# Rows transposed two groups ahead, the first routing ahead of the third group, the queries loaded ahead of the zeros, and the relu sum written straight into the ring

## What was changed

Five things are moved. (1) Transposes, high and low halves run two groups ahead instead of one, the first batch is routed before the third group is transposed, and the picks of a later batch stand ahead of the low half of that group's values on VectorE. (2) The norm terms of tiles 4 to 15 come before the folding of the query and key weights on GpSimd, and VectorE folds the value weights; the small weights come in fewer loads, and the query and key weights come from SyncE's queue behind the rows. (3) SyncE loads the first queries ahead of the pads; the zeros have a tile of their own that is set at the start, [128, 128], read repeatedly by a broadcast. (4) The unit table is made after score step 2 instead of 4, the result rows at unit 6, and the register load of a unit stands ahead of the next unit's transposes. (5) The add of relu writes into the ring, the last sum works there in place, and one tanh buffer is left, free after the add. The scratch of the GpSimd DMAs goes from 1024 to 2048.

```diff
+        zeros = sb("zeros", [P, P], F32, ffn, "right")
...
-        def layer_norm_terms(engine, unit, step, part):
+        def layer_norm_terms(engine, unit, step, part, beside=None):
...
+                beside()
             for _ in range(3):
...
                     load_x(sp, 1)
                     load_x(sp, 2)
-                    sp.dma_start(ew0[:], expert_t[0:1, :].partition_broadcast(P)).then_inc(ew0_in, 16)
-                    sp.dma_start(ew[:, 1, :], expert_t[P:D, :]).then_inc(ew_in[1], 16)
-                    sp.dma_start(ew[0:1, 0, :], expert_b).then_inc(ew_in[0], 16)
-                    sp.dma_start(ew[1:113, 0, :], expert_t[1:113, :]).then_inc(ew_in[0], 16)
-                    sp.dma_start(ew[113:P, 0, :], expert_t[113:P, :]).then_inc(ew_in[0], 16)
+                    sp.dma_start(wq_sb[:], rows(wq)).then_inc(qk_in, 16)
+                    sp.dma_start(wk_sb[:], rows(wk)).then_inc(qk_in, 16)
+                    sp.dma_start(ew0[:], expert_0.partition_broadcast(P)).then_inc(ew0_in, 16)
+                    for k in (1, 0):
+                        sp.dma_start(ew[:, k, :], expert_rows[k * P:(k + 1) * P, :]).then_inc(ew_in[k], 16)
 
                 @block.gpsimd
...
-                    less_first(wv_f, wv_sb, 2).then_inc(v_folded, 1)
+                    layer_norm_terms(pool, nc.gpsimd, Steps(pool, ln_steps[1]), 1)
+                    pool.wait_ge(small_in, 16)
                     pool.wait_ge(qk_in, 32)
-                    less_first(wq_f, wq_sb, 0)
-                    less_first(wk_f, wk_sb, 1).then_inc(qk_folded, 1)
-                    layer_norm_terms(pool, nc.gpsimd, Steps(pool, ln_steps[1]), 1)
+                    less_first(nc.gpsimd, wq_f, wq_sb, 0)
+                    less_first(nc.gpsimd, wk_f, wk_sb, 1).then_inc(qk_folded, 1)
...
                             mm = nc.tensor.matmul(ps_b[:, h, :], wv_f[:, k, h * P:(h + 1) * P], wo_sb[:, k, :],
                                                   start=h > 0 and k == 0, stop=k == KD - 1)
+                        if h == 0:
+                            pe.wait_ge(pool_const, 6)
+                            xn_transposes(pe, 0)
                     mm.then_inc(v_product, 1)
-                    pe.wait_ge(pool_const, 6)
-                    xn_transposes(pe, 0)
...
                     act.dma_start(bo_sb[:], bo).then_inc(o_in, 16)
-                    act.dma_start(wq_sb[:], rows(wq)).then_inc(qk_in, 16)
-                    act.dma_start(wk_sb[:], rows(wk)).then_inc(qk_in, 16)
                     normalise(act, 0)
+                    xn_high(act, 0)
+                    normalise(act, 1)
                     act.wait_ge(v_product, 1)
                     nc.scalar.copy(vg_hi[:, :, 0:D], ps_b[:]).then_inc(v_high, 1)
-                    xn_high(act, 0)
-                    normalise(act, 1)
...
+                    nc.vector.memset(zeros[:], 0.0).then_inc(zeros_set, 1)
...
-                    layer_norm_terms(dve, nc.vector, Steps(dve, ln_steps[0]), 0)
...
+
+                    def fold_values():
+                        dve.wait_ge(v_in, 16)
+                        dve.wait_ge(small_in, 16)
+                        less_first(nc.vector, wv_f, wv_sb, 2).then_inc(v_folded, 1)
+
+                    layer_norm_terms(dve, nc.vector, Steps(dve, ln_steps[0]), 0, beside=fold_values)
+                    dve.wait_ge(gate_in, 16)
+                    nc.vector.tensor_tensor(gw_f[:, 1, :], small_sb[:, 1, 0:E], gw0[:], ALU.subtract)
+                    nc.vector.scalar_tensor_tensor(gw_f[:, 0, :], gw0[:], not0[:], small_sb[:, 0, 0:E], ALU.mult, ALU.add
                                                    ).then_inc(w_steps, 1)
-                    statistics(dve, range(XEND[0], XEND[0] + 4))
                     dve.wait_ge(w_steps, 1)
                     nc.vector.tensor_copy(vg_hi[:, :, D:], gw_f[:]).then_inc(w_steps, 1)
+                    dve.wait_ge(w_steps, 2)
+                    nc.vector.tensor_tensor(vg_lo[:, :, D:], gw_f[:], vg_hi[:, :, D:].bitcast(F32), ALU.subtract)
+                    statistics(dve, range(XEND[0], XEND[1]))
+                    xn_low(dve, 0)
                     dve.wait_ge(v_high, 1)
-                    nc.vector.tensor_tensor(vg_lo[:, :, 0:D], ps_b[:], vg_hi[:, :, 0:D].bitcast(F32), ALU.subtract)
-                    dve.wait_ge(w_steps, 2)
-                    nc.vector.tensor_tensor(vg_lo[:, :, D:], gw_f[:], vg_hi[:, :, D:].bitcast(F32), ALU.subtract
+                    nc.vector.tensor_tensor(vg_lo[:, :, 0:D], ps_b[:], vg_hi[:, :, 0:D].bitcast(F32), ALU.subtract
                                             ).then_inc(v_low, 1)
-                    xn_low(dve, 0)
-                    statistics(dve, range(XEND[0] + 4, XEND[1]))
 
...
-            A_STEP = 4
+            xq_loaded, scores = [sem("xq_loaded0"), sem("xq_loaded1")], sem("scores")
+            A_STEP = 6
...
+            def load_queries(sp, j):
+                after(sp, scores, CPB * (j - 1))
+                for n, part in enumerate(xq[j % 2]):
+                    sp.dma_start(part[:].bitcast(F32), xt_dram[j, n]).then_inc(xq_loaded[j % 2], 16)
...
             def _(sp):
-                zeros = ew0[:, 0:UT * D]
-
                 def pad(first_row):
-                    sp.dma_start(xs_dram[first_row, :].rearrange("(p t) d -> p (t d)", t=UT), zeros).then_inc(padded, 16)
+                    sp.dma_start(xs_dram[first_row, :].rearrange("(p t) d -> p (t d)", t=UT).rearrange("p (c n) -> p c n", n=P),
+                                 zeros[:].rearrange("p (o n) -> p o n", o=1).broadcast_to([P, UT * D // P, P])
+                                 ).then_inc(padded, 16)
 
                 for f in range(NG):
                     sp.wait_ge(xt_lo, f + 1)
                     for n, part in enumerate((k_hi, k_lo)):
                         sp.dma_start(xt_dram[f, n], group(part, f).bitcast(F32)).then_inc(st_stored[f], 16)
+                sp.wait_ge(st_stored[0], 32)
+                sp.wait_ge(a_product, 1)
+                load_queries(sp, 0)
                 sp.wait_ge(zeros_set, 1)
...
+
+                xn_transposes(pe, 1)
                 pe.wait_ge(v_low, 1)
-                for f in range(2 * NG):
-                    if f + 1 < NG:
-                        xn_transposes(pe, f + 1)
-                    if f - 1 in BEND:
+                values(0)
+                values(1)
+                xn_transposes(pe, 2)
+                xn_transposes(pe, 3)
+                ranks(0)
+                for f in range(2, 2 * NG):
+                    if f + 2 < NG:
+                        xn_transposes(pe, f + 2)
+                    if f - 1 in BEND[1:]:
                         ranks(BEND.index(f - 1))
                     if f == A_STEP:
...
 
-                act.wait_ge(qk_folded, 1)
-                for f in range(2 * NG):
-                    if f + 1 < NG:
-                        xn_high(act, f + 1)
+                xn_high(act, 1)
+                split_v(0)
+                normalise(act, 2)
+                split_v(1)
+                xn_high(act, 2)
+                normalise(act, 3)
+                xn_high(act, 3)
+                normalise(act, 4)
+                for f in range(2, 2 * NG):
                     if f + 2 < NG:
-                        normalise(act, f + 2)
+                        xn_high(act, f + 2)
+                    if f + 3 < NG:
+                        normalise(act, f + 3)
+                    if f == 2:
+                        act.wait_ge(qk_folded, 1)
...
 
-                for f in range(2 * NG):
-                    if f + 1 < NG:
-                        xn_low(dve, f + 1)
-                    if f < 4:
-                        statistics(dve, range(XEND[1] + 4 * f, XEND[1] + 4 * f + 4))
-                    if f - 1 in BEND:
+                xn_low(dve, 1)
+                split_v(0)
+                split_v(1)
+                pick_first(0)
+                pick_second(0)
+                xn_low(dve, 2)
+                slots(0)
+                xn_low(dve, 3)
+                logit_diffs(0)
+                for f in range(2, 2 * NG):
+                    if f + 2 < NG:
+                        xn_low(dve, f + 2)
+                    if f in BEND[1:]:
+                        pick_first(BEND.index(f))
+                        pick_second(BEND.index(f))
+                    if f - 1 in BEND[1:]:
...
                     if f < NG:
...
-                    if f - 1 in BEND:
+                    if f - 1 in BEND[1:]:
...
+                    if f in (2, 3):
+                        first_tile = XEND[1] + 8 * (f - 2)
+                        statistics(dve, range(first_tile, first_tile + 8))
...
-                    if f in BEND:
-                        pick_first(BEND.index(f))
-                        pick_second(BEND.index(f))
...
-            th = [sb("th0", [P, KPC, GW], F32, att)]
+            th = sb("th", [P, KPC, GW], F32, att)
...
-            TABLE_STEP = 4
+            TABLE_STEP = 2
...
```

(106 more changed lines are left out.)

28 lines of the change are left out of this document (6 added, 22 removed).

## The program it belongs to

```python
xn = _layernorm(x)                                  # x: (1, 4096, 256)
q = xn @ Wq.T + bq; k = xn @ Wk.T + bk; v = xn @ Wv.T + bv
qk = q @ k.T
theta = 0.5 + 0.2 * sigmoid(qk) + 0.15 * tanh(qk) + 0.1 * relu(qk)
s = softmax(theta) @ v @ Wo.T + bo
gates = softmax(xn @ gate_w.T + gate_b)             # 8 experts
top_gates, top_idx = top_k(gates, 2)
expert_out = einsum('bsh,eoh->bseo', xn, expert_w) + expert_b
g = silu((take(expert_out, top_idx) * top_gates).sum(2))
out = x + s * g
```

## Baseline

| what | value |
|---|---|
| median of 3 runs | 1042.61 us (1040.54 to 1046.04) |
| profiled execution, and its span | 1045.92 us, 1044.2 us |
| TensorE, VectorE, ScalarE, GpSimd busy | 930.5, 674.9, 627.8, 715.0 us |
| TensorE busy from 0 to 125 us | 80.61 of 125 us |
| TensorE busy from 125 to 195 us | 32.02 of 70 us |
| TensorE busy from 195 to 290 us | 86.21 of 95 us |
| TensorE busy from 290 to 1010 us | 704.86 of 720 us |

### One profiled run, no edit

One profiled execution on the slowest core, in us unless ns is written; L12 is line 12 of the kernel. 1 busy time (PEld: TensorE's weight loads), 2 busy tenths in 40 slices (PEclk: granted clock), 3 DMA queues, 4 the chain that ended last, 5 costly groups with the idle time before them and its releaser, 6 DMA issues.

```text
span 1044.2 us, 18728 instructions
## 1 busy us (share of the span) xinstructions
PE 930.5 (89%) x7372; PEld 914.1 (88%) x7372; DVE 674.9 (65%) x883; ACT 627.8 (60%) x777; POOL 715.0 (68%) x412
## 2 busy tenths in 40 slices
PE   3757935589979999999999999999999999999987
PEld 2657935588869999999999999999999999999877
DVE  5564716433256777767677777777777776767765
ACT  1442413345446777767676776767677776767644
POOL 3345650000029898989899898989989898989950
PEclk9687968699989999999999999999999999999988
DMA  9444350467720010101011010101101010110110
GB/s 314 159 173 161 118 205 10 122 212 216 222 68 31 11 57 26 41 26 37 31 31 57 21 47 24 38 27 35 53 10 56 27 41 26 37 32 11 36 43 13
DMA packets 48522, 75.94 MB, mean 73 GB/s; under 512 B 6451, under 2 KB 27956, under 8 KB 48052
## 3 DMA queue, kind: packets, MB, share of 16 engines
q1 hardware_dynamic: 35440, 47.20, 14.4%
q0 software_dynamic: 6144, 16.79, 4.8%
q10 hardware_dynamic: 6852, 10.77, 2.8%
HBM read 39.60 MB, written 35.13 MB: 72 GB/s over the span
## 4 chain that ended last, share of the span: by engine, by line
PE 80%; DVE 7%; ACT 4%; issue 3%; DMA 2%; SPq 2%; POOL 1%; ACTq 1%; DVEq 0%; POOLq 0%
PE ps_s L681 34%; PE ps_o L975 11%; PE ps_o L976 11%; PE ps_o L977 11%; PE ps_y L753 5%; PE ps_t L740 2%; PE ps_v L420 2%; PE ps_r L445 1%; ACT th L688 1%; DVE th L704 1%; SPq L383 1%; DMA xr<-expert_rows_scratch 1%; ACT ps_s L692 1%; DVE ring L708 1%; ACT x_all L198 1%
## 5 line engine op out<-in xcount | busy, mean ns | idle before, releaser
L1125 POOL TENSOR_TENSOR ring<-ring,top_z 128x1024 f32<-128x1024 f32 x120 | 289.6, 2414 | 146.7 <-ACT top_z L1036 145.6
L1131 POOL TENSOR_TENSOR p_lo<-ring,p_hi 128x1024 fp32r<-128x1024 f32 x120 | 290.0, 2416 | 57.8 <-ACT p_hi L1030 57.8
L681 PE MATMUL ps_s<-xq_hi,k_hi 128*128 128x256 f32 x1024 | 296.0, 289 | 31.0 <-DMA xq_lo<-xn_t_scratch 18.3
L975 PE MATMUL ps_o<-vals,p_hi 128*128 128x258 f32 x1024 | 293.6, 287 | 7.8 <-DVE x_in L1064 3.9
L681 PE MATMUL ps_s<-xq_hi,k_lo 128*128 128x256 f32 x1024 | 293.9, 287 | 0.0
L681 PE MATMUL ps_s<-xq_lo,k_hi 128*128 128x256 f32 x1024 | 293.8, 287 | 0.0
L976 PE MATMUL ps_o<-vals,p_hi 128*128 128x256 f32 x1024 | 290.7, 284 | 0.0
L977 PE MATMUL ps_o<-vals,p_lo 128*128 128x258 f32 x1024 | 290.3, 283 | 0.0
L708 DVE SCALAR_TENSOR_TENSOR ring<-ps_s,th 128x1024 f32<-128x1024 f32 x128 | 156.5, 1223 | 135.9 <-ACT ps_s L692 135.9
L681 PEld LDWEIGHTS ps_s<-xq_hi,k_hi 128*128 128x128 f32 x1024 | 200.2, 196 | 32.9 <-DMA xq_lo<-xn_t_scratch 18.7
L688 ACT ACTIVATE th<-ps_s 128x1024 f32<-128x1024 f32 x128 | 131.6, 1028 | 120.5 <-PE ps_s L681 115.1
(11 more groups left out here) (184 smaller groups left out, 1026.7 us busy)
## 6 DMA issues: line engine op xcount, KB each, us to landing
xr<-expert_rows_scratch SPq DMA_DIRECT2D x39, 256.0 KB, 3.5
expert_out_scratch<-y_sb ACTq DMA_DIRECT2D x39, 256.0 KB, 3.5
xn_t_scratch<-k_hi SPq DMA_DIRECT2D x16, 256.0 KB, 2.6
xn_t_scratch<-k_lo SPq DMA_DIRECT2D x16, 256.0 KB, 3.2
xq_hi<-xn_t_scratch SPq DMA_DIRECT2D x16, 256.0 KB, 2.6
xq_lo<-xn_t_scratch SPq DMA_DIRECT2D x16, 256.0 KB, 2.9
x_in<-in_x SPq DMA_DIRECT2D x32, 128.0 KB, 2.1
out_y<-x_in SPq DMA_DIRECT2D x32, 128.0 KB, 1.9
```

Source lines behind the costliest of these rows:

```text
L681: mm = nc.tensor.matmul(ps_s[:, s % 2, kt, :], left, right, start=n == 0, stop=n == 3 * KD - 1)
L975: nc.tensor.matmul(o[:, 0:VW], hi, v[:, 0:VW], start=begin, stop=False, skip_group_check=True)
L1125: nc.gpsimd.tensor_tensor(ring[d % RING][:], ring[d % RING][:], top_z[:, d // CPB % 2].broadcast_to([P, KPC, GW]), ALU.subtract).then_inc( ...
L1131: nc.gpsimd.tensor_tensor(p_lo[:, e % PBUF], ring[e % RING][:], p_hi[:, e % PBUF].bitcast(F32), ALU.subtract).then_inc(p_lo_done, 1)
```

## On the chip

New time over old: 0.9597, so faster.

The changed kernel took 999.62 us (median of 4 runs, 996.37 to 1003.29); the kernel before, on the same chip, 1043.16 us. The ratio is 0.9597 (95% interval 0.9563 to 0.9632): 43.5 us less. The profiled execution took 1003.29 us, its span is 1001.6 us. TensorE is busy 925.7 us (930.5 before), VectorE 673.2, ScalarE 627.4, GpSimd 711.8: hardly any work went away, waits did.

What follows compares the result with a forecast made beforehand. The prediction took TensorE to bound 290 to 1010 us (704.86 of 720 us busy), so gains lie ahead of the units: 14 + 9 + 5 + 9 = 37 us less, giving 1005 us, from 994 to 1016 us.

Steps and rivals of the forecast that it cites:

- The load ahead of the zeros is worth 14 us: Start of the scores: queries loaded ahead of the zeros on SyncE's queue no longer hold the first score, 14 us.
- The keys come 9 us earlier, 7.6 of it from the norm terms: Before the scores: the new order hides TensorE's 7.6 us wait behind GpSimd's norm terms and a little of the picks, 9 us.
- The early tanh gives 5 us over five steps: First score to first expert product: last sum overlaps next tanh, a step takes 4.8 instead of 5.8 us, 5 us over five.
- Table, result rows and first load move under the steps, 9 us: Behind the early score steps: table, result rows and first unit load, formerly in series, move under the steps, some 9 us.
- The scatters end near 143 us and don't hold the units: Before the units, expected to start near 158 us: earlier first routing lets scatters end near 143 us, so they shouldn't hold them.
- One tanh buffer might cost half a microsecond a step: Rival, overlapped score steps: one tanh buffer and earlier ring slot cost 56 us over some 112 steps, near 1062 us; slower 0.03.

## Looking back

### Why the prediction was right

The forecast was 1005 us, 37 us less; measured were 999.62 us, 43.5 us less. The place was right: all but 1.6 of the 42.6 us by which the profiled span shrank lie ahead of the store of the last unit, and so ahead of the overlapped attention, which took 750.5 us from its first score before and 749.0 after. That the sum came so near is luck in part: one of its terms was some 4 us too large, and what it didn't count gave 6.4 us (2.4 in the first score, 2.4 in the units and 1.6 behind them).

**The main cause.** Before, TensorE stood still twice on the way to the units: 13.8 us from the last key half to the first score, because the queries were loaded behind 15 pads (0.02 us busy in that stretch), and 14.0 us from the last sum of the fifth score step to the first expert product, because unit table, result rows and first unit load ran one after the other (2.20 us busy). The change closes the first wait outright and leaves 2.6 us of the second. In the two traces the keys come 11.5 us earlier, 13.7 us less pass from there to the first score, 13.5 us less from the first score to the first expert product (which starts at 156.07 us instead of 194.74), 2.4 us less in the units, and 1.6 us less after them. So some 27 of the 42.6 us lie where the two holes were, with the steps between them, and most of the rest is the earlier keys.

**"The load ahead of the zeros is worth 14 us": the size was right, its cause only in part.** The forecast was that the scores wait only because the query load stands behind the zeros on SyncE's queue. The wait of 13.7 us did go. But with the load alone moved, in the kernel before, the time fell by only 6.9 us (1035.57 us): the first score was ready at 130.99 us and the first tanh started at 141.45, when the last pad had landed, because ScalarE waited for the pads too. And with the load put back behind the pads in the changed kernel the time rose by 7.9 us (1007.54 us), the first score by 4.6 us. The order of the load, the zeros' own tile, which lets the pads start at 85.58 instead of 125.46 us, and the dropped wait of ScalarE make the 14 us together; the forecast had named the first alone. The last two were not tried apart.

**"The keys come 9 us earlier, 7.6 of it from the norm terms": right.** They came 11.5 us earlier. With the norm terms put back behind the folding of the weights, the last key half came 6.5 us later (127.2 us, and 1004.46 us in all); with the loops put back to one group ahead it came 3.5 us later (124.3 us), which is little more than the 2.6 us by which two traces with the same first part differed. What is left of the 11.5 us, the loads and the folding of the value weights among it, was not tried alone. What failed is a reading of the waits. The forecast let the wait of 7.6 us behind GpSimd's norm terms go, and with it only a small part of the wait for the picks. Measured, ScalarE's wait behind those terms fell from 7.2 to 1.3 us, but TensorE's total wait for normalised rows did not fall (11.1 us before, 12.3 after), since one of 7.3 us behind VectorE's norm terms of the last 16 tiles came in its place; and the wait for the picks fell from 19.6 to 7.7 us. One could take from this that the picks made the gain. They did not: without their overlap the wait for them is 18.9 us, but the one for rows drops to 5.8. A wait that is shortened hands part of its time to the next one on the same chain.

**"The early tanh gives 5 us over five steps": wrong, it gives about 1 us.** With the tanh buffer free after the add, a step was put at 4.8 us instead of 5.8, from the chain of ScalarE and VectorE alone. With the tanh put back behind the last sum the time stayed (998.55 us), and the stretch from first score to first expert product grew from 35.2 to 36.25 us. What the forecast left out is TensorE: a score may start only when the last sum two steps earlier has freed its PSUM buffer, and after that wait 24 products take 4.5 to 5.1 us instead of 3.1. The first 13 products of the score at 129.84 us start 0.21 us apart, those at 120.87 us 0.12 us apart: the lower of the clock's two levels, 1.2 instead of 2.4 GHz, after 2.99 us of waiting (the granted clock is 0.63 from 130 to 134 us and 1.00 from 120 to 124). The Trainium skill (TensorE: Matmul & The Clock Gate, Part 1, "What's actually happening") says that the gate passes either half or all of the pulses, never something between; the two spacings agree. The early tanh did shorten the way from the first tanh to the fifth step's last sum by 2.6 us, but the sixth step's score, 5.06 us long, then ended after that sum and held the first unit's transposes.

**"Table, result rows and first load move under the steps, 9 us": right as a net.** Of the 14.0 us behind the steps 11.4 went, but the table is not free in its new place: from 140.0 to 144.3 us VectorE does nothing else, in the chain. With the table back after the fifth step the first expert product came 4.7 us later; result rows and unit load were not put back alone. Together, the stretch from first score to first expert product shrank by 13.5 us; the forecast had 5 + 9 = 14, and that this sum fits is luck in part. About 1 us of the 13.5 is the early tanh. Another 2.4 us were not counted: the first score took 5.50 us before, after TensorE had waited 15.1 us for it, at a granted clock of 0.51, and takes 3.12 now, straight behind the keys, at 1.00. With the load put back behind the pads it took 5.08 us again, so this belongs to the closed wait. What is left for the table, the rows and the load is 10 us.

**"The scatters end near 143 us and don't hold the units": right.** The last was issued at 141.01 us, the first unit was loaded from 145.10.

**"One tanh buffer might cost half a microsecond a step": it did not.** There are 121 such steps (128 less the first seven), not some 112, and so this would have been 60 us. The overlapped stretch became 1.5 us shorter, with TensorE busy 731.08 of 754 us against 733.65 of 756.

**What the forecast left out: the units.** It counted nothing there. Both traces with the old unit code need 93.6 and 94.9 us from the first expert product to the last store, six with the new one 84.3 to 91.3 us. In the old trace TensorE waits 13 times for nothing but its own instructions ahead of an expert product, 4.8 us in all; in the new one that wait is gone, as fits the register load that now stands ahead of the next unit's transposes. The old traces also enter the units at the lower clock level (in the kernel before it was 0.58 from 195 to 200 us, and the first twelve products took 2.92 us instead of 1.68), but with the table put back after the fifth step the new code does so too. All this was read from the traces and not tried alone. The changed kernel's own profiled execution has the longest of the six, 91.3 us: there the stores of earlier unit outputs held ScalarE for 14.2 us, against 7.8 to 11.6 in the other five, and TensorE's granted clock was 0.80 between 205 and 210 us. Why that execution differs is open; two of the four runs of the changed kernel were near 996.5 us and two near 1003 us.

### What to carry to other kernels

Before crediting a moved load with a wait, look for every engine that waits for the same earlier work: here a queue and ScalarE both stood behind the pads, and moving one of them paid half. For each serial tail between two busy stretches, ask which of its links needs the last step and which only needed data that was there long before; the latter can be started steps earlier, but they cost their own time on the engine that does them. And take a stretch's gain from the moments at its two ends, not from the total of one wait.

### What was not expected of the hardware

GpSimd's indirect scatters mostly follow each other every 1.27 us, but before, with a scratch of 1024 for these DMAs, seven of the 64 waited 2.0 to 3.7 us more, 18.5 us in all, with nothing shown that they waited for; after, with 2048, two did, 5.8 us in all. The last was issued at 156.66 us before and at 141.01 after; what the scratch alone gives was not tried.

The pads that read a tile of [128, 128] repeatedly, in pieces of 512 B, landed in 3.7 us (median), those that read 2 KB per partition in 2.4 us, and 15 of them took SyncE 33.9 us to issue instead of 16.2, part of which is a wait for the counts. They lie off the chain where the load stands ahead of them.
